# A decoder with experts on one core: quads of keys and queries loaded during self attention, the setup in another order, tokens and bias added by transfers

## What was changed

Only the first quad is loaded ahead of a batch, in setup as in cross attention; the other three are loaded by SyncE's queue in self attention, each behind a row of maxima, and TensorE waits for a quad where it first uses it. The setup makes half of keys and queries first, stores their pieces by chunk, and splits most weights at its end. Tokens and bias are added by GpSimd during self attention into a buffer, stored to DRAM, and added to the residual by two accumulating transfers. GpSimd no longer makes low parts of expert weights: VectorE makes all of them, eight once the slot stores are issued and eight in the experts' block; the first tables and gathers are issued there too. Buffers and semaphores move accordingly (not shown).

```diff
+ADD_AFTER = sum(e[0] == "st" for e in SELF[:SELF.index(("pieces", UNITS[-2]))]) + 1
...
-FIRST_QKV = first_uses(chunks("y1T", KC) + QKV_STAGES)
+FIRST_QKV = first_uses(chunks("y1T", KC) + [("qk", 2 * NCH), (("v", 0), TPC // 2), (("v", 1), TPC // 2), ("qk2", 2 * NCH)])
...
+QUAD_LOADS = (1 + NCH) * NTERM
...
-    POOL_SPLITS = ("wfc", "wml")
+    POOL_SPLITS = ("wfc",)
...
+    def pieces_out(sp, m):
+
+        n, c = QK[m]
+        sp.wait_ge(qk_pieces, m + 1)
+        sp.dma_start(qk_dram[n, :, :, cut(c)], piece[:, n % 2, :, cut(c)]).then_inc(qk_out[n], 16)
+
+    def quad_loads(g):
+
+        n, h = g * Q4 // HH * 2, g * Q4 % HH
+        heads, rows = slice(g * Q4, (g + 1) * Q4), slice(h * D, (h + Q4) * D)
+        loads = [(ks[t * D:(t + 1) * D, heads, :], qk_dram[n + 1, rows, KPIECE[t], :]) for t in range(NTERM)]
+        loads += [(qs[t * D:(t + 1) * D, c, heads, :], qk_dram[n, rows, QPIECE[t], cut(c)]) for t in range(NTERM) for c in range(NCH)]
+        return [(dst, src.rearrange("(h d) t -> d h t", d=D)) for dst, src in loads]
...
+    def stacked(sp):
         sp.wait_ge(ones_in, MP * 16)
-        sp.wait_ge(stack_in, ((1 + NCH) * KC * NTERM + more) * 16)
+        sp.wait_ge(stack_in, QUAD_LOADS * 16)
+        for n in range(2, 2 * KC):
+            sp.wait_ge(qk_out[n], NCH * 16)
...
-            pieces_out(sp, 0)
-            pieces_out(sp, 1)
-
+            for m in range(EARLY_QK):
+                pieces_out(sp, m)
+            sp.wait_ge(lo_dve, 2)
+            sp.wait_ge(res_ready, NCH)
+            for n in range(2):
+                sp.wait_ge(qk_out[n], NCH * 16)
+            for dst, src in quad_loads(0):
+                sp.dma_start(dst, src).then_inc(stack_in, 16)
+            for m in range(EARLY_QK, len(QK)):
+                pieces_out(sp, m)
             sp.wait_ge(cleared, 3 * 16)
-            sp.wait_ge(lo_dve, len(split_list) - len(POOL_SPLITS))
-            sp.wait_ge(lo_pool, len(POOL_SPLITS))
-            sp.wait_ge(res_ready, NCH)
             rows_of_ones(sp, ones_in)
-            for n in range(2 * KC):
-                if n >= 2:
-                    pieces_out(sp, n)
-                if n >= 1:
-                    stack(sp, n - 1, stack_in)
-            stack(sp, 2 * KC - 1, stack_in)
             stacked(sp)
...
-            inverse_deviation(pool, NORMS_QKV["y0"], 1e-5)
-            low_of_weight(pool, nc.gpsimd, POOL_SPLITS[0], lo_pool)
-            inverse_deviation(pool, NORMS_QKV["y1"], 1e-10)
-            for name in POOL_SPLITS[1:]:
-                low_of_weight(pool, nc.gpsimd, name, lo_pool)
...
+            inverse_deviation(pool, NORMS_QKV["y0"], 1e-5)
+            inverse_deviation(pool, NORMS_QKV["y1"], 1e-10)
             pool.wait_ge(ln_done, NORMS_QKV["y1"] + 1)
             pool.wait_ge(loaded, 7 * 16)
             for c in range(NCH):
                 start_residual(c)
-            pool.wait_ge(mdone, 5)
-            qkv_pool(pool, 0, len(QK))
+            qkv_pool(pool, 0, EARLY_QK)
+            for name in POOL_SPLITS:
+                low_of_weight(pool, nc.gpsimd, name, lo_pool)
+            qkv_pool(pool, EARLY_QK, len(QK))
...
-            norm_scale(dve, NORMS_QKV["y1"], y0, y1)
+            dve.wait_ge(mdone, 3)
+            nc.vector.tensor_scalar(mask_f[:], mask_f[:], -NEG, NEG, ALU.mult, ALU.add).then_inc(mdone, 1)
             for name in ("wqk", "wv"):
                 low_of_weight(dve, nc.vector, name, lo_dve)
+            norm_scale(dve, NORMS_QKV["y1"], y0, y1)
             for c in range(NCH):
                 low_parts(dve, FIRST_QKV["y1T", c], c * KC, actT, c)
-            dve.wait_ge(mdone, 3)
-            nc.vector.tensor_scalar(mask_f[:], mask_f[:], -NEG, NEG, ALU.mult, ALU.add).then_inc(mdone, 1)
+            dve.wait_ge(loaded, 7 * 16)
+            qkv_vector(dve, FIRST_QKV, 0, EARLY_QK)
+            values_vector(dve, FIRST_QKV, 0)
+            values_vector(dve, FIRST_QKV, 1)
             dve.wait_ge(mdone, 4)
             nc.vector.tensor_tensor(xhide_q[:], mask_f[:], any_key[:].unsqueeze(2).to_broadcast([P, NT, S2]),
                                     ALU.mult).then_inc(mdone, 1)
-            dve.wait_ge(loaded, 7 * 16)
-            dve.wait_ge(mdone, 5)
-            values_vector(dve, FIRST_QKV, 0)
-            qkv_vector(dve, FIRST_QKV, 0, EARLY_QK)
+            qkv_vector(dve, FIRST_QKV, EARLY_QK, len(QK))
             for name, _, _ in split_list:
                 if name not in ("wqk", "wv", *POOL_SPLITS):
                     low_of_weight(dve, nc.vector, name, lo_dve)
-            values_vector(dve, FIRST_QKV, 1)
-            qkv_vector(dve, FIRST_QKV, EARLY_QK, len(QK))
-            nc.vector.memset(heads_of(v[:])[:, :, :, D], 1.0).then_inc(v_ones, 1)
-            nc.vector.memset(v[:, :, H * VH:], 1.0).then_inc(v_ones, 1)
...
             pe.wait_ge(lo_dve, 2)
+            qk_tensor(pe, FIRST_QKV, 0, EARLY_QK)
             values_tensor(pe, FIRST_QKV, 0)
-            qk_tensor(pe, FIRST_QKV, 0, EARLY_QK)
             values_tensor(pe, FIRST_QKV, 1)
             qk_tensor(pe, FIRST_QKV, EARLY_QK, len(QK))
...
                 for g, row in enumerate(ROWS):
                     maximum_rows(g, row)
+                    if row in UNITS[0:2 * (GROUPS - 1):NCH]:
+                        for dst, src in quad_loads(row[0] + 1):
+                            sp.dma_start(dst, src).then_inc(quad_in, 16)
+                    if row == UNITS[-3]:
+                        load_x(sp, xr, b, xr_in)
                 if not more:
                     for n in range(N // P + 1):
                         sp.dma_start(acc_dram[n * P:(n + 1) * P, :], y_dram[N:N + P, :]).then_inc(acc_clear, 16)
 
                 sp.wait_ge(sum_done, N_SUM)
-                load_x(sp, xr, b, xr_in)
...
+                def tokens_and_bias(n):
+
+                    if n == ADD_AFTER:
+                        pool.wait_ge(xr_in, 16)
+                        nc.gpsimd.tensor_tensor(xr[:], xr[:], bml_s[:].unsqueeze(1).to_broadcast([P, NT, C]), ALU.add).then_inc(xb_ready, 1)
+                        pool.wait_ge(xb_ready, 1)
+                        pool.dma_start(xb_dram, xr[:]).then_inc(xb_out, 16)
+
+                maximum_pieces(pool, SELF, 0, tokens_and_bias)
                 for c in range(NCH):
                     inverse_deviation(pool, NORMS["y2", c], 1e-10, c)
+                pool.wait_ge(xb_out, (b + 1) * 16)
+                pool.sem_inc(xb_passed, 1)
+                for c in range(NCH):
+                    part = slice(c * TPC, (c + 1) * TPC)
+                    pool.wait_ge(ln_done, NORMS["y2", c] + 1)
+                    pool.dma_start(res[:, part, :], xb_dram[:, part, :], accum_op=ALU.add, max_dma_last_dim=4096).then_inc(xa_in, 16)
                 scatter(range(NT // 2))
 
-                pool.wait_ge(ln_done, NORMS["y2", NCH - 1] + 1)
-                pool.wait_ge(xr_in, 16)
-                pool_once(pool, nc.gpsimd.tensor_tensor(res[:], res[:], xr[:], ALU.add))
-                nc.gpsimd.tensor_tensor(res[:], res[:], bml_s[:].unsqueeze(1).to_broadcast([P, NT, C]), ALU.add).then_inc(xa_ready, 1)
-                pool.wait_ge(xa_ready, 1)
...
-                per_quad = N_XST // GROUPS
-                keys = key_loads()
-                loads = {n: keys[n // 2 - 1:n // 2] for n in range(2, 2 * len(keys) + 1, 2)}
-                for g in range(GROUPS - 1):
-                    queries = query_loads(g)
-                    for n in range(per_quad):
-                        loads.setdefault((g + 1) * per_quad + n + 1, []).extend(queries[n * len(queries) // per_quad:(n + 1) * len(queries) // per_quad])
+                loads = {2 * n: load for n, load in enumerate(quad_loads(0), 1)}
+                assert min(n for n in loads if n > 2 * NTERM) > N_XST // GROUPS and max(loads) <= N_XST
...
                     if n in loads:
                         pool.wait_ge(st_done, N_ST + n)
-                        for load in loads[n]:
-                            load_of_next(pool, load)
+                        pool.dma_start(*loads[n]).then_inc(next_in, 16)
 
                 maximum_pieces(pool, CROSS, len(ROWS), loads_of_next if more else None)
+                for c in range(NCH):
+                    inverse_deviation(pool, NORMS["y4", c], 1e-5, c)
                 if more:
-                    pool.wait_ge(st_done, N_ST + N_XST)
-                    for load in query_loads(GROUPS - 1):
-                        load_of_next(pool, load)
-                for c in range(NCH):
-                    inverse_deviation(pool, NORMS["y4", c], 1e-5, c)
-                if not more:
-                    for e in range(EARLY_LOW):
-                        pool.wait_ge(expert_high, e + 1)
-                        nc.gpsimd.tensor_tensor(expert_lo[0][:, e, :], expert_raw[0][:, e, :], expert_hi[0][:, e, :].bitcast(F32),
-                                                ALU.subtract).then_inc(expert_low, 1)
-                    pool.wait_ge(expert_low, EARLY_LOW)
```

(121 more changed lines are left out.)

1 line of the change is left out of this document (removed).

## The program it belongs to

```python
def attn_layer(x):                       # L0_attn: causal self attention, then an MLP
    x = x + attention(layernorm(x), w_attn, b_attn, w_proj, b_proj)
    h = new_gelu(layernorm(x) @ w_fc.T + b_fc)
    return x + (h @ w_mlp_proj.T + b_mlp_proj)

x = x + attn_layer(layernorm(x))
x = x + cross_attention(ctx, layernorm(x), ctx, mask)     # 154 keys
# experts
scores = xt @ gate_w
ew, ei = top_k(scores, 2); ew = softmax(ew)
h = gelu(einsum('td,edf->etf', xt, w1) + b1, approximate=False)
o = einsum('etf,efd->etd', h, w2) + b2
y = layernorm(xt + o, ln_g, ln_b)
x = x + einsum('et,etd->td', wE, y)      # wE: the weights of the two chosen experts, else 0
```

## Where the time went without the edit

| what | value |
|---|---|
| time, median of 3 (lowest, highest) | 2085.3 us (2080.62, 2088.29) |
| the profiled execution: its time, its span | 2083.36 us, 2081.6 us |
| busy, share of the span | PE 77%, DVE 58%, ACT 39%, POOL 33% |
| granted TensorE clock over the span | 0.882 |
| 60 to 80 us, 80 to 100 us | PE busy 0 and 0 us, 147 and 148 GB/s |
| first to last maximum matmul of cross attention, batch 1 | 397.9 to 465.9 us |
| the same in the last batch, with no loads of a next batch | 1589.0 to 1639.4 us |
| TensorE's wait for the rows of maxima (L1477), last batch | 2.3 us |
| GpSimd adds tokens (L978) and bias (L979), batch 1 | 4.63 us and 4.88 us |
| one low part of the hidden layer on VectorE (L1212), beside no such addition | 0.74 us |
| one slot store's issue (L418), lone and beside VectorE's low parts | 0.96 us and 1.97 us |

### One profiled run, no edit

One profiled execution on the slowest core, in us unless ns is written; L12 is line 12 of the kernel. 1 busy time (PEld: TensorE's weight loads), 2 busy tenths in 40 slices (PEclk: granted clock), 3 DMA queues, 4 the chain that ended last, 5 costly groups with the idle time before them and its releaser, 6 DMA issues. The chain is left out here.

```text
span 2081.6 us, 32781 instructions
## 1 busy us (share of the span) xinstructions
PE 1597.3 (77%) x10699; PEld 1020.5 (49%) x10700; DVE 1205.7 (58%) x2875; ACT 804.3 (39%) x1600; POOL 680.9 (33%) x819
## 2 busy tenths in 40 slices
PE   3169878686998776869977778799875924999992
PEld 2024357534343664344446643443573424888882
DVE  7167565444883754367737443776543473877783
ACT  3026642232465333415644233166432542333331
POOL 6000043433000453410005434000321063877774
PEclk9669999888899998969999889699997957999996
DMA  3920010753000135520010544100305241434346
GB/s 135 149 25 2 2 47 16 166 85 104 1 2 4 52 53 137 89 83 2 2 42 15 98 119 90 55 2 2 105 15 122 92 121 31 65 64 65 62 66 111
DMA packets 99409, 129.89 MB, mean 62 GB/s; under 512 B 37252, under 2 KB 80412, under 8 KB 97332
## 3 DMA queue, kind: packets, MB, share of 16 engines
q1 hardware_dynamic: 69844, 69.45, 15.2%
q0 software_dynamic: 29424, 58.64, 14.2%
HBM read 85.77 MB, written 49.93 MB: 65 GB/s over the span
## 5 line engine op out<-in xcount | busy, mean ns | idle before, releaser
L1053 ACT ACTIVATE probs<-psa 128x512 f32<-128x512 f32 (+3 forms) x928 | 427.8, 516 | 471.1 <-PE psa L1383 282.2
L1180 DVE TENSOR_REDUCE negp<-psd 128x1 f32<-128x512 f32 (+3 forms) x768 | 384.7, 552 | 177.7 <-PE psd L1374 145.7
L1372 PE MATMUL psd<-ks,qs 96*128 96x512 bf16 (+3 forms) x768 | 268.3, 364 | 82.7 <-PEq L401 60.7
L1380 PE MATMUL psa<-qs,ks 98*128 98x512 bf16 (+3 forms) x768 | 251.9, 343 | 20.3 <-DMA qs<-mrow 14.0
L1321 PE MATMUL psv<-probs,v 128*32 128x512 f32 (+4 forms) x2048 | 235.7, 535 | 0.0
L879 POOL CAST mpiece<-negp 128x16 bf16<-128x16 f32 (+1 forms) x48 | 9.7, 202 | 644.4 <-DVE negp L1165 340.6
L1372 PEld LDWEIGHTS psd<-ks,qs 96*128 96x128 bf16 x768 | 77.2, 101 | 255.5 <-DVE negp L1180 135.7
L1185 DVE TENSOR_REDUCE negp<-psd 128x2 f32<-128x308 f32 x256 | 112.8, 474 | 121.4 <-PE psd L1472 119.1
L1380 PEld LDWEIGHTS psa<-qs,ks 98*128 98x128 bf16 x768 | 75.8, 100 | 91.8 <-ACT probs L1053 35.4
L1374 PE MATMUL psd<-hide_q,identb 128*128 128x128 bf16 x512 | 120.7, 239 | 0.0
L471 ACT CAST actT_hi<-psd 128x512 fp32r<-128x512 f32 x96 | 52.9, 588 | 156.9 <-PE psd L465 156.7
(11 more groups left out here) (280 smaller groups left out, 3969.2 us busy)
## 6 DMA issues: line engine op xcount, KB each, us to landing
qs<-xq_pieces SPq DMA_DIRECT2D x96, 128.0 KB, 6.7
qk_pieces<-piece POOLq DMA_DIRECT2D x24, 384.0 KB, 3.6
ks<-qk_pieces POOLq DMA_DIRECT2D x36, 256.0 KB, 4.8
qs<-qk_pieces POOLq DMA_DIRECT2D x144, 64.0 KB, 2.8
w_raw<-w SPq DMA_DIRECT2D x16, 512.0 KB, 4.5
xq_pieces<-piece POOLq DMA_DIRECT2D x16, 384.0 KB, 6.0
moe_second_sum<-moe_tokens SPq DMA_DIRECT2D x33, 128.0 KB, 2.6
y<-x SPq DMA_DIRECT2D x4, 1024.0 KB, 7.9
```

Of the source, the lines that this page charges most:

```text
L1053: nc.scalar.activation(probs[:, n % PR, off:], psa[:, n % NA, off:], ACT.Exp, scale=D ** -0.5).then_inc(exp_done, 1)
L1180: nc.vector.tensor_reduce(negp[:, slot_, a // CH, at:at + 1], psd[:, u % ND, 0:b - a], AX.X, ALU.max, negate=True).then_inc(d_free, 1)
L1372: last = nc.tensor.matmul(bank[:, 0:bnd - a], qs[0:KS, i // TPC, h, i % TPC * P:(i % TPC + 1) * P], ks[0:KS, h, a:bnd], start=True, stop=n ...
L1380: last = nc.tensor.matmul(bank[:, off:], ks[0:KSM, h, j * P:(j + 1) * P], qs[0:KSM, c, h, off:], start=True, stop=not diag)
```

## Expected

The prediction priced TensorE's waits in setup, tokens and bias, cross attention and ahead of the experts, less loads in self attention: 39 + 24 + 12 + 5 - 10 = 70 us. It forecast 2015 us, range 1980 to 2048.

## On the chip

Run time went down by 6.1%.

The kernel after takes 1958.88 us (1956.77 to 1960.47, 4 runs), against 2086.78 us for the kernel before (2080.62 to 2088.29, 4 runs): a ratio of 0.9392, 95% interval 0.937 to 0.9414. The profiled execution spans 1955.0 us, 126.6 us less than before; its mean granted clock is 0.896 of full speed (before 0.882).

What follows compares the result with a forecast made beforehand.

Steps and rivals of the forecast that it cites:

- The loads in cross attention: Cross attention: with 18 loads instead of 60, TensorE waits less for rows of maxima; 4 us in three batches, 12 us.
- The setup: Ahead of the first maximum: TensorE's 57.1 us wait for stacked keys and queries keeps about 18 us, saving 39 us.
- Tokens and bias: First MLP: transfers replace GpSimd's two additions, which slow VectorE's subtractions; 6 us in each of four batches, 24 us.
- The loads in self attention: Self attention: three quads, 4.5 MB, on the queue of the rows of maxima give back 2 to 3 us a batch, 10 us.
- strongest other way: Self attention: 18 loads hold up each second row of maxima by 8 us, 96 us against 80 won; 2101 us.
- The way into the experts: Ahead of the experts: GpSimd's slot stores go first and VectorE's low parts move behind them; 5 us net.

## Afterwards

### Why the prediction was wrong in size and right in direction

**The main cause.** The three quads of keys and queries, 4.5 MB a batch, cost time where they stood and none where they went. With all quads loaded ahead of a batch again the new kernel took 2031.7 us instead of 1958.9: 73 us of the gain of 128. Of these, the loads in cross attention are 30 us (put back alone: 1989.3 us). The rest, 42 us by difference, is in the main the stretch ahead of the first batch, where the first maximum came at 102.8 us instead of 64.9, 37.9 us later. A further 35 us are the transfers of tokens and bias: with GpSimd's two additions put back it took 1994.1 us. About 20 us remain: by the traces TensorE's first work in setup comes 7.7 us earlier, and batch 4's way into the experts gained about 10 us. The shares were measured one by one in the new kernel and need not add up exactly: in batch 4 with the experts the additions cost 10.0 us when put back, although this stretch gained only 12.7 us in all.

**The loads in cross attention, forecast at 12 us, are 30 us.** This is the term with the largest error. The prediction read TensorE's wait for rows of maxima, 10.7 us with the loads against 2.3 us in the last batch without, and then took only half of the difference, 4 us a batch, without a row that asks for it. The wait fell nearly all the way, to 2.8 us, although 1.5 MB of loads stay. And the wait is not the whole price: the same 349 matmuls between the first and the last full score were busy for 53.7 us at a mean granted clock of 0.90 of full speed before, and for 50.1 us at 0.95 after, and the stretch went from 63.2 to 51.8 us. The clock goes with the loads: with them put back alone the matmuls of this stretch were busy for 53.4 us at 0.90 again. These two rows (span from the start in us, PE busy, PEld, DVE, ACT, POOL, clock, DMA share, GB/s) are of the kernel before and of the kernel after:

```profile
416.90:480.10 63.20, 53.68 (x349) 22.91 (x348) 22.39 (x55) 25.83 (x44) 23.64 (x50) 0.90 0.52 83
```

```profile
354.70:406.50 51.80, 50.05 (x349) 21.64 (x348) 22.32 (x55) 25.84 (x44) 10.58 (x24) 0.95 0.11 31
```

That it was the bytes, and not GpSimd's issuing, its waits or the number of packets, is shown by a run with as many loads in the same places and 2.3 MB instead of 6: 1960.0 us, and the rows landed after 2.5 us, where full loads made it 4.2, with 2098 packets on GpSimd's queue against 2496. The Trainium skill, page "DMA: Bandwidth & Descriptors", section "Issuing engines are not separate DMA queues", says that transfers started by different engines run on the same 16 DMA engines and interleave. This trace agrees: rows issued by SyncE landed later because of GpSimd's bulk.

**The setup, forecast at 39 us, is 52 us.** The mechanism held: TensorE's wait for the stack fell from 57.1 to 14.8 us, 3 us more than forecast. The rate was taken too high for these loads alone: at 147 GB/s 4.5 MB are 31 us, but put back they moved the first maximum by 37.9 us, at 114 to 124 GB/s. What the sum lacked was a term for the new order. Before, VectorE's scalings ran beside GpSimd's splits of two weights:

```profile
12.59 6.87 DVE L433 TENSOR_SCALAR y<-y,mv,rstd 128x256 f32<-128x256 f32 x8 [1.92 <-POOL rstd L442]
...
25.02 9.65 DVE L433 TENSOR_SCALAR y<-y,mv,rstd 128x256 f32<-128x256 f32 x8 [0.82 <-POOL rstd L442]
```

After, they run alone, eight in 2.68 and 2.67 us, and TensorE's first transposes came 7.7 us earlier, at 27.1 us. With one of the two splits put back, they came 4.2 us later. Some 6.5 us more of the 52 belong neither to the three quads nor to the earlier start; no run isolated them.

**Tokens and bias, forecast at 24 us, are 35 us.** The wait for the hidden layer's low parts was read rightly (23.7 us with the additions put back, against a forecast of 24). What was missing is a wait further on: with the additions put back TensorE waited 9.7 us more for the rests of the next batch's queries and keys (what is left of them after ScalarE's first piece), and 2.3 us more for rows in self attention. By the traces the rests come late because ScalarE waits longer for the stores of earlier pieces to land before it writes over them, 68.4 us in all against 59.8. GpSimd's additions take 9.5 us, but in the first batch it then idles 5.8 and 9.2 us before its next pieces are due, so it was not late for them. Why the stores held ScalarE longer stays open. The Trainium skill, page "SBUF — State Buffer", section "Who interferes with whom", says that a VectorE instruction with two SBUF inputs contends with a GpSimd instruction that reads SBUF. The low parts are of that kind, and the traces agree: one took 1307 ns on average with the additions put back, 725 ns without.

**The loads in self attention, forecast to give back 10 us, gave back nothing.** Self attention of batch 1 took 152.9 us before and 153.1 after, with the DMA engines' share up from 0.01 to 0.29; its rows landed after 1.8 us (median) in both. The 18 loads of a quad are issued within 9 us, and the next row is due 18 us or more after the one before it. The prediction's strongest other way, in which the loads of each quad hold up a row of maxima by 8 us, 96 us in all, fails on the same numbers. In these traces the traffic at the moment of a small urgent transfer costs, not the amount in the stage; no run put the loads of self attention on top of a row.

**The way into the experts, forecast at 5 us, gave about 10 us, for another reason.** From the last full score of batch 4 to the experts' first product it is 90.0 us before and 79.9 us after. The forecast was that slot stores would go ahead of VectorE's low parts. They did not: the low parts started at 1583.0 us with nine of sixteen stores to come, and three stores still took 1.96 to 1.97 us (four before). The semaphore that was to hold VectorE did not hold it until GpSimd had issued its stores, though it stands behind them in GpSimd's program; why, no run tried. The gain came from what the prediction did not price: GpSimd no longer makes low parts beside the last normalisation, eight scalings of which took 381 to 412 ns each after the change and up to 2439 ns before, and TensorE's wait for them fell from 11.9 to 4.1 us (before, then after):

```profile
PE psd L465 <- DVE tok L433: 11.9, 2, 7.8
```

```profile
PE psd L468 <- DVE tok L436: 4.1, 1, 4.1
```

This is read from the traces; no run isolated it.

**The range** (1980 to 2048 us) left room for 35 us beyond the forecast. All five terms erred to the same side, by 18 us (cross attention), 13 (setup), 11 (tokens and bias), 10 (self attention) and 5 (the way into the experts), 57 us together. The direction was no luck, as the four gains had the right sign and what was to be given back came to nothing; the size failed above all at the half taken in cross attention and at the two orders of work, in setup and ahead of the experts, that had no term of their own.

### What to carry to other kernels

A small transfer on the critical path can pay for bulk that another engine issued, as SyncE's rows did here for GpSimd's loads: move bulk to the stretch between two urgent transfers, and price it by the landing time of the small ones, not by the share of the DMA engines. When a background transfer or an engine's side work is taken off a stage, follow the chain behind it to the end; here a third of the gain of one term lay further on. Where a wait is compared between a batch that has the load and one that has none, use the whole difference unless a row says otherwise, and add the time that the matmuls lose to a lower granted clock in the stalled stretch.

### What the runs showed that was not expected

A run with 60 issues by GpSimd's queue in cross attention, small ones, took the same time as one with 18 (1960.0 and 1958.9 us); issues of 0.5 us each and their waits for scores were hidden. GpSimd's semaphore increment behind sixteen indirect stores let VectorE go with nine of them still to be issued. And with all four quads loaded ahead of a batch again, while TensorE stands idle in setup, the loads move at 114 to 124 GB/s, with the DMA engines' busy share at 0.96 to 1.12, in packets of 1 and 2 KB, where the stack of three quads takes 38 us.
